# A query projection one unit earlier, the small tables with the weights, and the first splits on another engine, in a four-layer attention kernel

## The diff under test

It has four parts.

1. The job of q3 goes from unit 3 to unit 2, behind q2 (`q_jobs`); in unit 3 only v is left. Its followers go too. In b the casts and low parts of q2 and q3 are taken together. In d VectorE rotates q3 behind the low part of q2, GpSimd's sum is due at 6.2 of unit 2, ScalarE's cast behind that of oT, and the low part is VectorE's last in unit 2. The counts in the waits follow (`q_before`, `rots_before`).
2. `constants` is due at T - 38.5 and waits only for `ready(sp, 1)`. For this the small tables lie elsewhere in SBUF. The scaling of bk is one early unit later, and in d the first rotation waits for the tables.
3. In b (`LOWS="gpsimd"`) the first ten splits are GpSimd's; in d they stay VectorE's. On GpSimd they stand between the additions of stage a's bias to the residual (L530).
4. In stage c the buffers xp0 and xp1 change places in SBUF.

```diff
+        def q_jobs(c):
+            return ((0,), (1,), (2, 3), ())[c % HALF] if jobs_at(c) else ()
+        def q_before(c):
+            return HALF * (c // HALF + 1) + (0, 1, 2, 4)[c % HALF]
         def rots_before(c):
-            return 5 * (c // HALF + 1) + (0, 1, 3, 4)[c % HALF]
+            return 5 * (c // HALF + 1) + (0, 1, 3, 5)[c % HALF]
...
             def constants():
-                yield T - 22.5
-                ready(sp, 2)
+                yield T - 38.5
+                ready(sp, 1)
...
+        def split_lows(eng):
+            for kind, n in SPLITS:
+                yield split_at(kind, n) + 0.7
+                if kind == "w":
+                    high, dst, src = weight_parts(n)
+                    eng.wait_ge(act_w, FIRST.index(n) + 1)
+                    eng.tensor_tensor(dst, src, high, ALU.subtract).then_inc(s_w, 1)
+                else:
+                    eng.wait_ge(s_ctx_high, n + 1)
+                    eng.tensor_tensor(ctxT[:, 1, n], ctx_raw[:, n], ctxT[:, 0, n], ALU.subtract).then_inc(s_ctx_split, 1)
...
+            if LOWS == "gpsimd":
+                yield from split_lows(pool)
...
-                    if i == 1:
+                    if i > 0:
                         yield at(c, 6.2)
-                        rope_sum(r + 1, dve_q, c + HALF + 1)
+                        rope_sum(r + 1, dve_q, q_before(c) + 1)
...
-                    pe.wait_ge(s_w, weight(g, "q", i) + 1)
-                    bank_read(c, "q")
-                    product(pe, ps_job[:, BANK_Q[i]], pairs(lambda a, kc: wq[:, a, i, kc]), pairs(lambda a, kc: xnT[:, a, kc, tok])).then_inc(pe_q, 1)
+                    for j in q_jobs(c):
+                        if j == 3:
+                            yield at(c, 4.5)
+                        pe.wait_ge(s_w, weight(g, "q", j) + 1)
+                        bank_read(c, f"q{j}")
+                        product(pe, ps_job[:, BANK_Q[j]], pairs(lambda a, kc: wq[:, a, j, kc]), pairs(lambda a, kc: xnT[:, a, kc, tok])).then_inc(pe_q, 1)
...
-                if jobs_at(c) and rope and i == 1:
+                if jobs_at(c) and rope and i in (1, 2):
                     act.wait_ge(s_sum, rots_before(c) + 2)
-                    act.copy(kT[nhalf][:, 0], roped[:]).then_inc(act_kv, 1)
+                    if i == 1:
+                        act.copy(kT[nhalf][:, 0], roped[:]).then_inc(act_kv, 1)
+                    else:
+                        act.copy(qT[nhalf][:, 0, 3], roped[:]).then_inc(act_q, 1)
...
-                if jobs_at(c) and (i % 2 == 1 or not rope):
-                    q_low(c, i, nhalf)
+                if i > 0 or not rope:
+                    for j in q_jobs(c)[0:1 if rope else 2]:
+                        q_low(c, j, nhalf)
...
+                if jobs_at(c) and rope and i == 2:
+                    q_low(c, 3, nhalf)
...
-        b, b_over = grouped_attention(nc, stack, B_AT, B_AT - 43.0, 2.0, "b_", ...
+        b, b_over = grouped_attention(nc, stack, B_AT, B_AT - 43.0, 2.0, "gpsimd", "b_", ...
-        d, d_over = grouped_attention(nc, stack, D_AT, D_AT - 50.0, 2.7, "d_", ...
+        d, d_over = grouped_attention(nc, stack, D_AT, D_AT - 50.0, 2.7, "vector", "d_", ...
```

More of the change, by code:

```diff
@@ L799, in correlation_and_quantized_ffn, with grouped_attention @@
     return Programs(sync, gpsimd, tensor, scalar, vector), ready
-def grouped_attention(nc, held, T, READ, PITCH, tag, resid, xnT, ctxT_dram, w, tables, codes, signed, shared, ready):
+def grouped_attention(nc, held, T, READ, PITCH, LOWS, tag, resid, xnT, ctxT_dram, w, tables, codes, signed, shared, ready):
     rope = tables is not None
@@ L1014, in gpsimd @@
                     pool.tensor_tensor(resid[:, c], resid[:, c], bo[:], ALU.add).then_inc(s_xb, 1)
-                if jobs_at(c) and rope:
+                if q_jobs(c) and rope:
                     yield at(c, 4.6)
@@ L1189, in scalar @@
                 if jobs_at(c):
-                    if rope:
+                    if not rope:
+                        for j in q_jobs(c):
+                            act.wait_ge(pe_q, q_before(c) + (j == 3) + 1)
+                            high(qT[nhalf][:, 0, j], four(BANK_Q[j]), q_bias(c, j)).then_inc(act_q, 1)
+                    elif q_jobs(c):
                         act.wait_ge(s_sum, rots_before(c) + 1)
                         act.copy(qT[nhalf][:, 0, i], roped[:]).then_inc(act_q, 1)
-                    else:
-                        act.wait_ge(pe_q, c + HALF + 1)
-                        high(qT[nhalf][:, 0, i], four(BANK_Q[i]), q_bias(c)).then_inc(act_q, 1)
                     if i == 1 and not rope:
@@ L1321, in vector @@
                     dve.tensor_tensor(x_b, ps_o[:, c % 2], x_b, ALU.add).then_inc(dve_x, 1)
-                if jobs_at(c) and rope and i % 2 == 0:
-                    q_low(c, i, nhalf)
+                if jobs_at(c) and rope and i == 0:
+                    q_low(c, 0, nhalf)
                 yield at(c, 9.5)
```

93 lines of the change are left out of this document (43 added, 50 removed).

## The computation

```
q = (query @ Wq + bq).reshape(B, L, NKV, G, HDIM)
k_, v_ = jnp.split(kv @ Wkv + bkv, 2, axis=-1)
scores = jnp.einsum('blkgd,bmkd->bkglm', q, k) * scale
attn = jax.nn.softmax(scores, axis=-1)
o = jnp.einsum('bkglm,bmkd->blkgd', attn, v).reshape(B, L, NHEAD * HDIM)
return o @ Wo + bo
# layer 3: q, k -> x * cos + rot * sin
```

## Baseline

| | |
|---|---|
| median of three runs | 2156.07 us (2152.79 to 2165.09) |
| the profiled execution | 2165.07 us |
| its span | 2163.3 us |
| mean granted clock | 0.910 |
| busy: TensorE, VectorE | 1830.2 us (85%), 1491.5 us (69%) |
| busy: ScalarE, GpSimd | 1069.9 us (49%), 1008.9 us (47%) |

### One profiled run, no edit

The page is one execution under the profiler, slowest core; times in us unless marked ns, Lnnn a source line. Parts: engine busy times, 40 slices in busy tenths (PEclk is TensorE's granted clock), DMA queues, the critical chain, the costliest instruction groups (busy, mean ns, idle before and its releaser), DMA issues.

```text
span 2163.3 us, 26370 instructions
## 1 busy us (share of the span) xinstructions
PE 1830.2 (85%) x8645; PEld 1483.8 (69%) x8645; DVE 1491.5 (69%) x2745; ACT 1069.9 (49%) x2556; POOL 1008.9 (47%) x879
## 2 busy tenths in 40 slices
PE   4764689999999999766866689999999999868879
PEld 3543577777777788554644578778778788757657
DVE  6556489989989985456352578677777778747750
ACT  3333377777777775412324244545554553326630
POOL 3653156655655654413324256665765652006730
PEclk8887799999999999976866899999999999979989
DMA  3001111121121110110002111111111110011120
GB/s 112 6 1 68 36 54 45 46 67 45 51 62 44 55 54 15 50 54 1 1 0 68 44 30 35 40 44 35 35 40 44 30 45 10 24 44 51 37 68 34
DMA packets 53992, 88.00 MB, mean 41 GB/s; under 512 B 8992, under 2 KB 15648, under 8 KB 53600
## 3 DMA queue, kind: packets, MB, share of 16 engines
q1 hardware_dynamic: 53856, 86.33, 13.0%
HBM read 75.56 MB, written 10.75 MB: 40 GB/s over the span
## 4 chain that ended last, share of the span: by engine, by line
PE 29%; DVE 25%; issue 13%; POOLq 11%; POOL 8%; ACT 6%; DVEq 6%; DMA 1%; SPq 0%; ACTq 0%
POOLq L326 7%; PE c_ps L66 6%; DVE b_st_u L253 6%; POOLq L324 4%; PE d_ps_job L66 4%; PE a_ps L66 4%; POOL d_roped L1000 3%; DVEq L254 3%; PE e_ps L66 3%; PE b_ps_job L66 2%; PE b_ps_o L66 2%; PE d_ps_s L66 2%; PE b_ps_s L66 2%; ACT b_st_sign L234 2%; DVE b_qT L1235 1%
## 5 line engine op out<-in xcount | busy, mean ns | idle before, releaser
L66 PE MATMUL d_ps_job<-xnT,d_wq 128*128 128x512 f32 x768 | 203.0, 415 | 3.9 <-DMA d_mask<-in_mask_dram 3.9
L66 PE MATMUL b_ps_job<-xnT,b_wq 128*128 128x512 f32 x768 | 195.9, 405 | 7.5 <-DMA b_bo<-in_bo_dram 5.8
L66 PE MATMUL b_ps_o<-b_wo,b_oT 128*128 128x512 f32 x768 | 188.9, 395 | 10.7 <-DVE b_oT L1235 10.7
L1000 POOL TENSOR_TENSOR d_roped<-d_rot_a,d_rot_b 128x512 f32<-128x512 f32 x80 | 103.0, 1288 | 192.9 <-DVE d_rot_b L1244 192.7
L66 PE MATMUL d_ps_o<-d_wo,d_oT 128*128 128x512 f32 x768 | 189.7, 395 | 2.9 <-DVE d_oT L1234 2.9
L253 DVE SCALAR_TENSOR_TENSOR b_st_u<-b_st_sign,b_st_u 128x512 f32<-128x512 bf16 x182 | 181.0, 995 | 9.0 <-issue 0.4
L323 POOL TENSOR_SCALAR b_pt_sign<-b_pt_sign 128x512 f32<-128x512 f32 x112 | 79.6, 711 | 210.4 <-ACT b_pt_sign L315 200.1
L66 PEld LDWEIGHTS b_ps_o<-b_wo,b_oT 128*128 128x128 f32 x768 | 141.7, 188 | 50.3 <-DVE b_oT L1235 21.6
L66 PEld LDWEIGHTS d_ps_job<-xnT,d_wq 128*128 128x128 f32 x768 | 147.1, 198 | 35.1 <-issue 4.5
L66 PEld LDWEIGHTS d_ps_o<-d_wo,d_oT 128*128 128x128 f32 x768 | 143.9, 188 | 37.5 <-DVE d_oT L1234 4.0
L66 PEld LDWEIGHTS b_ps_job<-xnT,b_wq 128*128 128x128 f32 x768 | 143.3, 193 | 36.6 <-issue 8.3
(11 more groups left out here) (365 smaller groups left out, 4420.4 us busy)
## 6 DMA issues: line engine op xcount, KB each, us to landing
b_raw<-in_wq_dram SPq DMA_DIRECT2D x32, 256.0 KB, 2.6
b_raw<-in_wo_dram SPq DMA_DIRECT2D x32, 256.0 KB, 2.6
d_raw<-in_wq_dram SPq DMA_DIRECT2D x32, 256.0 KB, 2.6
d_raw<-in_wo_dram SPq DMA_DIRECT2D x32, 256.0 KB, 2.6
e_nat<-dequantized SPq DMA_DIRECT2D x30, 256.0 KB, 3.1
b_st_v<-in_quantized_dram SPq DMA_DIRECT2D x13, 256.0 KB, 3.0
dequantized<-b_st_u SPq DMA_DIRECT2D x13, 256.0 KB, 2.8
a_ctx_in<-in_ctx_dram SPq DMA_DIRECT2D x8, 256.0 KB, 5.4
```

What stands on the lines that cost most here:

```text
L66: i = pe.matmul(out, a, b, start=first and t == 0, stop=last and t == len(terms) - 1)
L1000: pool.tensor_tensor(roped[:], rot_a[:], rot_b[:], ALU.add).then_inc(s_sum, 1)
```

## Timing with the edit

Change in run time: -0.84%.

The changed kernel takes 2144.26 us (median of 11 runs, 2133.93 to 2150.39), the kernel before 2160.87 (11 runs beside them, 2152.79 to 2170.56). The ratio is 0.9916, with a 95% interval of 0.9891 to 0.9941: faster, by 0.8%. The median forecast, 2142 on 2156.07, is a ratio of 0.9935.

A forecast was written before the change was run, and what follows sets the result against it. VectorE was taken to bound b; d lost some 4.2 us a half, not to a full engine. Terms -12 (d), -3 + 9 (b), -8 - 1 (starts), +1 (stage a) made -14: 2142 us from 2156.07, range 2112 to 2166.

The forecast's parts named there:

- b's start, -8: Start of b: with the small tables loaded earlier, TensorE's 5.78 us wait for bo goes; -8 us, bounds -5.8 and -8.5.
- d's start, -1: Start of d: the table wait is 3.86 us, but VectorE's first rotation waited only 1.11; -1 us, between 0 and -3.9.
- Stage a's end, +1: End of stage a: ten splits on GpSimd let the norm start up to 5 us sooner, but block VectorE nearly +4; +1 us.
- b, -3 and +9: Halves of b: -3 us for the ended 1.06 wait; +9 for a clock fall every third half, behind about 2.0 idle.
- A halves: In d, the half with its wait at the end, 42.22 us; forecast 43.3, with 3.0 of wait at the output product.
- B: In d, the half behind the A half, 42.44 us; forecast 38.3, without its slow first unit and last wait.
- the 2.9 us by which TensorE was to be early: In b, TensorE reaches unit 3's output product 2.9 us earlier, giving about 2.0 us of idle there.
- d, -12: Halves of d: a pair falls to 81.6 us from 84.1, the mean of five pairs; times five, -12 us.
- The wait only moves (1): Pairs of d give back their gain, b is unchanged, only the starts remain: about 2148 us; chance 0.20.
- The clock falls in every half of b (2): Behind b's output product in unit 3, 29 to 40 us in place of +9: 2168 us, slower; chance 0.15.
- No new wait (3): oT's low part comes in time; d gives -37 and b no +9: about 2108 us; chance 0.12.
- Stage a pays (4): GpSimd's splits hold up stage a's last norms and the -8 is eaten: 2150 us; chance 0.13.

The follow-up runs named there:

- q3_back: The changed kernel with q3's projection, cast, rotation and low part back in unit 3, the rest of the change kept: 2159.5 us, ratio 0.9969 to the kernel before.
- one_more_low: The changed kernel with one more VectorE instruction (0.75 us) in each half of b: 2151.1 us, ratio 0.9941 to the kernel before.

## Review

### Why the prediction was right, and where it was not

The time was right (2144.3 for 2142, the ratio 0.9916 for 0.9935). The time alone does not tell the forecast from rivals 1 and 4 (2148 and 2150); only the parts do, and they were less right. In the two profiles, without the first stretch, the change is worth 19.9 us where the sum had 14. b was forecast at +6 and came to -10.3, 16.3 us better. The rest was 10.6 us worse: d 5.5, stage a's end 2.4, b's start 0.9, and the way from b's last half to d's first scores 1.8. That the total came out so near is luck in good part.

- *b's start, -8.* Right: -7.1 in the profiles, and 6.8 us come back with the tables late. The wait went as the earlier trace rows had it.
- *d's start, -1.* Right, and small: -0.7 (47.8 to 47.1 us, as above). TensorE's 3.86 us for the table became 3.69 for the rotation; VectorE's slack of 1.11 was the better measure of the gain.
- *Stage a's end, +1, and the rival of it.* The mechanism was right, both sizes wrong: +3. Of the 5 us that the norm could have started sooner, 2.3 and 1.2 were seen. And the blocking, put at four times 0.9, was 8.1 us in five instructions, since the wider splits block longer: 2.23, 2.22 and 1.15 us for instructions of 0.16, under two splits of 2.3 and a bias sum of 1.3. The Trainium skill ("SBUF — State Buffer", section "SBUF: two separate sides") says that of a GpSimd instruction and a VectorE one with two SBUF inputs, or in a two-port mode, the one that starts first holds the shared ports for its whole length and the other is blocked. The trace agrees: all five end 0.02 us behind the end of the GpSimd instruction that they met. Those of L352 and L72 have a single input tensor, and no run shows in which mode they ran.
- *b, -3 and +9.* Both wrong. The new wait is at the predicted place, but 1.35 us in A halves and 0.9 in B, not 2.0, and the clock was 1.00 from the second half to the fifteenth; that term was 0. The step that failed is the 2.9 us by which TensorE was to be early. Unit 3 has one product less ahead of its output product, but unit 2 has it instead and grew by 1.8 us (8.93 to 10.74), so counted from the start of the half the same products stand ahead of it as before. What made TensorE earlier is a wait of 0.63 us in unit 2 that went. From the start of an A half it is ready for the output product at 35.1 instead of 35.8, 0.7 earlier, and oT's low part starts 0.4 later: 0.28 + 0.7 + 0.4 = 1.4. The halves shrank by 0.8 and not 0.2. My reading that VectorE goes from one instruction to the next was wrong in one place. At the start of every half it stood still twice, for the scores that waited for its own low part of q3 and then for a cast (the first two rows, before); in the changed kernel one shorter stop is left (the last row):

```profile
637.87 0.69 DVE L1280 TENSOR_REDUCE b_negmax<-b_ps_s 128x4 f32<-128x512 f32 x1 [0.39 <-PE b_ps_s L66]
638.95 0.69 DVE L1234 TENSOR_TENSOR b_probT<-b_ps_t,b_probT 128x512 fp32r<-128x512 f32 x1 [0.39 <-ACT b_probT L1174]
```

```profile
615.93 0.69 DVE L1256 TENSOR_TENSOR b_probT<-b_ps_t,b_probT 128x512 fp32r<-128x512 f32 x1 [0.28 <-ACT b_probT L1192]
```

That is 0.5 of the 0.8 us; the other 0.3 is busy time of VectorE (36.18 to 35.86 in a B half). q3_back brings the 0.8 back. That VectorE is the bound holds for A halves only (one_more_low).
- *d, -12.* The step was right in kind: A 43.3 forecast and 43.6 measured, B 38.3 and 39.0, the wait 3.0 and 3.6. The pair came to 82.7 instead of 81.6, against 84.0, and fifteen halves to -6.5. By the pieces: the wait is 0.6 longer, as the low part of q2 was put at its old place, 33.1 us into the A half, and came at 34.4, because GpSimd's sum ahead of it began 1.4 later; some of that was made good behind it, where the sum had too much for gaps. B is 0.7 longer than I had it, and half of that is a wait for d_probT, where I took B for a half without any.
- *The rivals.* The wait only moves (1): half true for d, false for b. The clock falls in every half of b (2): no, 1.35 us of idle do not bring it down. No new wait (3): no. Stage a pays (4): 3 us of the 8.

### What to carry to other kernels

When a value that an engine waits for is brought forward, look in each queue it passes for what now stands behind it: here d's pair gained 1.3 us by the early q3 and 2.9 once GpSimd's sum was out of the splits' way, and clearing the rest of oT's wait gave it to the probabilities. Judge an order by the length of the whole half, and not by the one wait that it removes. Before a product is counted as out of the way, count the work from the start of the half: what left one unit may stand in the one before. A table that the first instruction of a stage needs is loaded with the weights, and not behind the norm of the stage before. An engine that looks idle is not free if its instructions stop another one: ten splits moved to idle GpSimd cost 3 us. And take halves or units apart in the profile before adding up terms: a sum that hits the total can have two wrong terms in it.
